# Cross attention: the adds of the rotation on VectorE, and stream 1's head behind stream 0's lead steps

## The edit

Three edits. In every stage and on every engine, stream 1's head stands behind stream 0's lead steps. GpSimd's adds of the rotation are gone. VectorE does the two adds itself, behind the products of the second half, after a wait for its own products of that step.

```diff
@@ def two_streams
     turn()
-    for u in range(2):
-        for step in head:
-            do(u, -1, *step)
+    for step in head:
+        do(0, -1, *step)
     for step in steps[:lead]:
         do(0, 0, *step)
+    for step in head:
+        do(1, -1, *step)
     with eng.Fori(0, PAIRS - 1) as p:
@@ GpSimd, step_b
-                elif what == "keys":
-
-                    SB[u].wait(pool, "rope", p, 2 * a + 2)
-                    for k in range(2):
-                        pool.tensor_tensor(rp[u][:, 2 * k], rp[u][:, 2 * k], rp[u][:, 2 * k + 1], ALU.add) \
-                            .then_inc(stream[u]["rsum"], 1)
@@ VectorE, rotate
                 last.then_inc(stream[u]["rope"], 1)
+                if half == 1:
+                    SB[u].wait(dve, "rope", p, 2 * n + 2)
+                    for k in range(2):
+                        dve.tensor_tensor(rp[u][:, 2 * k], rp[u][:, 2 * k], rp[u][:, 2 * k + 1], ALU.add) \
+                            .then_inc(stream[u]["rsum"], 1)
```

## The program it belongs to

```python
def _rotate_half(x):
    half = x.shape[-1] // 2
    return jnp.concatenate([-x[..., half:], x[..., :half]], axis=-1)

def _apply_rope(x, sin, cos):
    return x * cos + _rotate_half(x) * sin
...
q_big = jnp.einsum('bshk,hkq->bshq', q_hk, w_kc_q)       # 16 heads, 192 wide
q_big = _apply_rope(q_big, sin_q[None, :, None, :], cos_q[None, :, None, :])
...
q_r = jnp.einsum('bshq,hqr->bhsr', q_big, W_qr)          # contracted with the keys' side
...
```

## Baseline

| | before |
|---|---|
| median of 3 runs | 1524.48 us (1521.68 to 1534.67) |
| the profiled execution, own time | 1528.73 us |
| its span | 1526.9 us |
| mean granted TensorE clock | 0.851 |
| TensorE matmuls busy | 1172.0 us, 77% |
| VectorE busy | 685.6 us, 45% |
| ScalarE busy | 396.7 us, 26% |
| GpSimd busy | 247.0 us, 16% |
| chain that ended last, by engine | PE 58%, DVE 18%, issue 7%, POOL 7%, ACT 3%, DMA 3%, SPq 2% |

### Profiler output for the unedited kernel

One profiled execution on the slowest core, in us unless ns is written; L12 is line 12 of the kernel. 1 busy time (PEld: TensorE's weight loads), 2 busy tenths in 40 slices (PEclk: granted clock), 3 DMA queues, 4 the chain that ended last, 5 costly groups with the idle time before them and its releaser, 6 DMA issues.

```text
span 1526.9 us, 19677 instructions
## 1 busy us (share of the span) xinstructions
PE 1172.0 (77%) x6882; PEld 875.3 (57%) x6882; DVE 685.6 (45%) x1783; ACT 396.7 (26%) x792; POOL 247.0 (16%) x310
## 2 busy tenths in 40 slices
PE   5977777778778399627677776777677867999998
PEld 3545454445455189515565665566556755777776
DVE  5034544644655356444445445544454423333333
ACT  2444434335344122103112210221031112111111
POOL 0000220220220400121431134024302200000000
PEclk9999778778788599859887877797689978999999
DMA  7630000000010289610000000001100000111111
GB/s 217 193 124 1 28 28 0 27 27 0 26 49 27 74 310 376 252 38 1 29 6 23 0 27 21 7 0 27 27 0 1 1 1 22 39 43 43 43 39 46
DMA packets 50384, 85.59 MB, mean 56 GB/s; under 512 B 9956, under 2 KB 28541, under 8 KB 50345
## 3 DMA queue, kind: packets, MB, share of 16 engines
q1 hardware_dynamic: 44201, 69.31, 13.6%
q0 software_dynamic: 6144, 15.77, 3.3%
HBM read 59.85 MB, written 26.22 MB: 56 GB/s over the span
## 4 chain that ended last, share of the span: by engine, by line
PE 58%; DVE 18%; issue 7%; POOL 7%; ACT 3%; DMA 3%; SPq 2%; DVEq 0%; POOLq 0%; ACTq 0%
PE bank L1058 9%; PE bank L1079 6%; PE bank L988 5%; PE bank L738 5%; POOL karea L578 4%; PE bank L974 3%; PE bank L918 3%; DVE nmx L1129 3%; DMA yg<-xrows 2%; PE bank L754 2%; PE bank L772 2%; PE bank L1033 2%; PE bank L803 2%; DVE karea L1311 2%; PE bank L781 2%
## 5 line engine op out<-in xcount | busy, mean ns | idle before, releaser
L1129 DVE TENSOR_REDUCE nmx<-bank 128x4 f32<-128x512 f32 x160 | 107.7, 687 | 81.2 <-PE bank L772 79.0
L988 PE MATMUL bank<-xnT,wqc 128*96 128x128 f32 x1024 | 142.7, 300 | 0.0
L988 PEld LDWEIGHTS bank<-xnT,wqc 128*96 128x96 f32 x1024 | 134.7, 185 | 6.0 <-DVE karea L1311 3.4
L614 ACT ACTIVATE PT<-bank 128x512 f32<-128x512 f32 x160 | 94.6, 598 | 117.7 <-PE bank L803 60.0
L516 POOL TENSOR_TENSOR var<-mv,eps 128x1 f32<-128x1 f32 x48 | 9.0, 188 | 639.9 <-DVE mv L1112 639.9
L1440 DVE TENSOR_TENSOR karea<-karea,bank 128x512 f32<-128x512 f32 x50 | 34.4, 689 | 167.8 <-PE bank L1058 167.8
L578 POOL TENSOR_TENSOR karea<-karea 96x512 f32<-96x512 f32 x64 | 80.4, 1276 | 162.7 <-DVE karea L1311 162.7
L1311 DVE TENSOR_TENSOR karea<-bank,cosq 96x512 f32<-96x512 f32 x64 | 44.0, 687 | 139.4 <-PE bank L974 76.7
L1079 PE MATMUL bank<-ye,karea 128*128 128x256 f32 x400 | 99.5, 392 | 0.0
L974 PE MATMUL bank<-karea,wqk 96*64 96x128 f32 x512 | 45.0, 331 | 69.7 <-POOL karea L578 69.7
L1058 PE MATMUL bank<-qT,wh 128*128 128x512 f32 x200 | 89.0, 445 | 2.4 <-DVE wl L1431 2.4
(11 more groups left out here) (250 smaller groups left out, 2251.1 us busy)
## 6 DMA issues: line engine op xcount, KB each, us to landing
area<-in_w_e SPq DMA_DIRECT2D x40, 320.0 KB, 4.6
xrows<-zrow SPq DMA_DIRECT2D x8, 1024.0 KB, 11.4
yg<-xrows SPq DMA_DIRECT2D x16, 512.0 KB, 5.4
area<-in_w_gu SPq DMA_DIRECT2D x25, 256.0 KB, 2.6
yrows<-ye SPq DMA_DIRECT2D x8, 512.0 KB, 4.9
yrows<-area SPq DMA_DIRECT2D x8, 512.0 KB, 4.9
ye<-in_w_d SPq DMA_DIRECT2D x25, 128.0 KB
more<-in_w_e SPq DMA_DIRECT2D x8, 320.0 KB, 4.9
```

Of the source, the lines that this page charges most:

```text
L614: act.activation(PT[u][:, n % 4], (PA, PB)[n % 2][u][:].rearrange("p (g t) -> p g t", g=4), ACT.Exp, scale=a.scale).then_inc(sg_["st_exp"], 1)
L988: last = pe.matmul((PA, PB)[half][u][0:HQ, 128 * h:128 * h + 128], wqc[:, c, lo:lo + HQ], xnT[u][:, c, :], start=(c == 0), stop=(c == KC - 1))
L1129: dve.tensor_reduce(nmx[u][:, 4 * n:4 * n + 4], (PA, PB)[n % 2][u][:].rearrange("p (g t) -> p g t", g=4), AX.X, ALU.max, negate=True).then ...
```

## Measured

The kernel now needs 3.7% less time.

| | before | after |
|---|---|---|
| median of 4 runs | 1527.11 us (1521.68 to 1534.67) | 1470.31 us (1468.58 to 1475.84) |
| ratio | | 0.9631, 95% interval 0.9579 to 0.9683 |
| span of the profiled execution | 1526.9 us | 1474.0 us |
| mean granted TensorE clock | 0.851 | 0.858 |
| VectorE busy | 685.6 us, 45% | 700.9 us, 48% |

The kernel is 57 us faster by the medians. TensorE's busy time hardly changed; what it lost is waiting. The granted TensorE clock doesn't explain the gain: in executions at 0.862 or 0.863 the kernel before took 1523 to 1527 us and the changed kernel 1469 to 1472 us. VectorE gained 64 adds, 41 us, but its busy time rose by 15 us only: its other operations became shorter, by 26 us in all.

The account below looks back on a forecast made before the run. The prediction took a ring of short handoffs in the second attention stage's rotation, with no engine full, as the bound. Its terms, 29 + 7 + 12 - 10 = 38 us, gave 1486 us, between 1468 and 1506 us.

Parts of the forecast that it names:

- order of the heads: Second attention stage's start: VectorE no longer waits for stream 1's gathers before stream 0's projection; 12 us gained.
- shorter adds: Rotation in the second attention stage: a pair takes 1.3 us, not 2.48; 1.2 us saved twenty-four times, 29 us.
- a hold-up that ends: Two tiny VectorE operations on the path in each of four iterations may shrink without GpSimd's adds beside them; 7 us.
- VectorE's load: VectorE runs 32 pairs, 42 us, ahead of the other stream's work, and a shortened chain uncovers the next; 10 us off.
- durations of the moved work: Rotation's adds on VectorE: 0.69 us for 512 columns, like a product of that size; a pair 1.3 us, not 2.48.
- The ring of handoffs: Rotation in the second attention stage: TensorE, VectorE, GpSimd, TensorE in turn bound it; some 24 of 32 pairs on the path.
- The way to the slower side: VectorE becomes the bottleneck in the rotation; 48 us given back, half of 42 us of adds on path; 1545 us; slower 0.03.

## Looking back

### Why the prediction was right in its direction, and which of its terms were off

The main cause of the outcome is the move of the two adds of the rotation from GpSimd to VectorE. With this move alone the kernel took 1483.37 us beside 1530.57 us before, 47 of the 57 us; with the new order of the heads alone it took 1518.78 us, 12 us less than before. The forecast was 1486 us, between 1468 and 1506 us; 1470.31 us lies in the range, at its fast end. For the move of the adds alone the forecast's terms came to 26 us (29 for shorter adds, 7 for a hold-up that ends, 10 off for VectorE's load). It measured 47 us: these terms were off in both directions, and that the total stayed in the range is in part luck.

**The durations of the moved work were right.** The prediction took an add on VectorE for as long as a product of that size, 0.69 us, and a pair for 1.3 us instead of GpSimd's 2.48 us. Measured: 0.684 us in the mean of 64 adds, and 1.29 us for a pair. The Trainium skill, page "GPSIMD Engine Reference", section "Elementwise — side-by-side cycle accounting", has GpSimd 1.96 times slower for such an add of 2048 columns. Here at 512 columns the medians are 1.26 us and 0.684 us, 1.8 times, so the trace comes near it.

**The order of the heads was right.** The prediction gave 12 us for VectorE no longer waiting for stream 1's gathers before it takes up stream 0's projection. Alone it measured 12 us, and between the kernel with the adds alone and the kernel with both 13 us by the medians, 9 us by their ratios to the kernel before. VectorE now starts the projection's result within 0.1 us of its end, where it came 13.7 us later.

**The term for GpSimd's hold-up of VectorE was too small.** The prediction gave 7 us, from two tiny operations in each iteration that lasted up to 1.26 us beside GpSimd's adds. When GpSimd made two adds into a dead buffer at each step, for which nobody waited, after VectorE's own were done, the changed kernel lost 22 us, from 1470.31 to 1492.76 us. The held-up operations are more than the two that were counted: the norms (three lines of 8, means of 0.73 to 0.88 us in the kernel before and 0.41 us after), the rotation of the keys (0.75 and 0.22 us) and the sums of the experts' rows. VectorE's waits for GpSimd's norms stayed the same (22.9 and 23.4 us), so the loss isn't GpSimd's own work coming later. In all, VectorE's other operations became 26 us shorter with the move, and the idle adds made them 28.5 us longer; the two operations that were counted make up 9 of the 26 us. So this term is about three times the forecast, as far as idle adds that start 1.3 us later hold up what the old ones did.

**The ring of handoffs was only part of the path, and VectorE's load was priced far too low.** In the second attention stage TensorE makes queries, VectorE multiplies them by the tables, the halves are added, and TensorE contracts the sums. The prediction had the shorter way from product through add to contraction as the gain, 1.2 us for 24 of 32 pairs, and charged 10 us for VectorE's new load. A gain does show at that handoff: TensorE waited 69.7 us for the sums in 24 waits before and 22.1 us in 8 after, also with the adds moved alone. But the price of VectorE's load isn't tied to it. Two idle adds of 1.4 us a pair on VectorE cost the changed kernel 45 us when they stood ahead of the real adds, and 42 us when they stood behind them, where TensorE's wait for the sums stayed at 22.1 us and its waits for the softmax, the attention's output and the context grew instead. So in this stage VectorE's order as a whole lies on the path, at some 1.3 us for each idle pair of 1.4 us, though VectorE is busy 48% of the span and 58% of an iteration of the loop (76.8 of 133 us). Its busy share hid that. A likely reason, not shown by a run of its own, is that one or the other of the two streams has its next step behind whatever VectorE does.

**How a load that costs so much still paid.** That is an estimate from these prices, and no run shows that they hold for the real adds: these, 1.29 us a pair, should cost VectorE's order 42 x 1.29 / 1.40 = 39 us. Since the move gained 47 us, the old adds must have cost about 86 us, more than the 80 us that 32 pairs of 2.5 us last. They lasted about twice as long as they do now and held up VectorE's other work besides. How these 86 us divide between the two wasn't measured, as the 22 us of hold-up and the shorter pairs may overlap. If they simply add, 64 us are left for the adds' own time, near the 60 us that GpSimd's adds held in the chain of waits before (11.4% of the 530 us from 700 to 1230 us). By this estimate the prediction's term for the load, 10 us, was mis-sized too, and what it left out of the adds' old price more than offset it.

**The way to the slower side** was VectorE as the new bottleneck, with the whole gain given back, at 1545 us. VectorE's load did come onto the path, but GpSimd's longer adds left it.

**Stage A.** In the changed kernel's trace the first layer ended 6 us later than before, which looked like a price of the new order. Its last scatter started at 526.7 us before and 532.9 us after, but also between 524.5 and 528.9 us in five kernels with the new order and at 531.6 us in one with the old. So the order doesn't decide it; what does stays open.

### What to carry to other kernels

Where two streams take turns on an engine that runs its list in order, its time can be on the path though it is half idle; put two idle operations there, once ahead of and once behind the step in question, before you price a move by the handoff alone. Here they cost 45 and 42 us. Work that moves onto such an engine still pays if it is shorter there and if the engine that it leaves was also holding this one up. Ahead of a loop, let no stream's first steps stand behind another stream's gathers.

### What the runs showed of the hardware that was not expected

GpSimd's adds hold up VectorE's operations whose inputs lie in SBUF and that start beside them, and not those that read PSUM. In the kernel before, a tiny subtraction and a tiny cast that started beside such a pair of adds, each 0.17 us long elsewhere, lasted 1.26 and 1.18 us, and each ended within 0.05 us of one of the two adds:

```profile
900.23 2.47 POOL L578 TENSOR_TENSOR karea<-karea 96x512 f32<-96x512 f32 x2 [7.19 <-DVE karea L1311]
900.26 1.26 DVE L1385 TENSOR_TENSOR nrest<-nmx,nm 128x16 f32<-128x16 f32 x1
901.55 1.18 DVE L1386 CAST nm<-nrest 128x16 bf16<-128x16 f32 x1
```

Beside GpSimd's idle adds that started with them, VectorE's adds of two SBUF operands went from 0.684 to 1.037 us in the mean, the longest from 0.69 to 1.77 us, and GpSimd's own from 1.276 us (before) to 1.536 us, while the products of the same size that read PSUM stayed at 0.686 us and the reductions from PSUM at 0.686 us. The Trainium skill, page "SBUF — State Buffer", section "Who interferes with whom", says: "A DVE instruction with two SBUF inputs contends with a GpSimd instruction that reads SBUF". The trace agrees, with 1.037 beside 0.684 us. The operations of the norms with one SBUF tensor were held up as well, 0.88 us beside 0.41 us.
